# A 7x7 convolution by pairs of output rows, in 420 products instead of 588

## The chip, the cores and the metric

The kernel runs on 8 cores of one Trainium2 chip. Each core takes 2 of the 16 images, and nothing passes between cores. The metric is the device time of the slowest core in microseconds. The profile shows one execution; core 3 was its slowest core.

## The reference, cut to what matters

```python
# x: (16, 128, 60, 108);  L0_tok_W: (128, 128*7*7)
def _L0_tok_ref(x, W, b):       # unfold 7x7, stride 3, padding 3 -> (16, 720, 128*49)
    feat = unfold(x, 7, 7, 3, 3, 3, 3)          # 20 x 36 output places for each image
    return jnp.einsum('blc,hc->blh', feat, W) + b

h = _L0_tok_ref(x, L0_tok_W, L0_tok_b)
h = h + _L0_attn_ref(_layernorm(h), ...)         # 8 heads, 720 tokens, rotary q and k
h = h + _L0_ffn_ref(_layernorm(h), ...)          # attention, layernorm, 8 experts, the best one
```

The convolution is the first of three parts. An output row needs 7 input rows, and two neighbouring output rows share 4 of them. The result has to hold single precision, which is why inputs and weights are split below.

## The kernel before, in words

**Convolution.** Channels lie on the 128 partitions. An image's 20 x 36 outputs are made in two halves of 10 rows, 360 columns each, in the PSUM banks CV and O. Each of the 49 taps of a half is one step `conv_tap` (L611) of three products: high part of the weights (`wch`) by high part of the input, low part (`wcl`) by high, high by low. That is 2 images x 2 halves x 49 x 3 = 588 products. TensorE's order is written out: a running number `t` counts the 196 taps, and tables say at which `t` other work is put in: `FIRST_AT` (L108) the steps of image 0's layernorm and projections, `MAX0_AT` (L111) the row maxima of the first attention unit, 48 products over 40 taps. All matmuls pass through the helper at L605.

**Splitting.** The input comes in chunks of 10 or 11 rows, the weights in chunks of taps. `split_rows` (L1087) makes high and low parts of the input on VectorE (the first three high parts are ScalarE's); `split_weights` (L1101) makes `wcl` after ScalarE has made `wch`. The split interleaves the columns by the stride of 3, so its source steps over 3 elements. GpSimd only clears borders, fills constants (`ones`, L1400) and does `normalise`, `rest` and `low` (L1426 to L1437) of the chain that leads to `q` and `k`.

**To the attention.** The conv of a half is evacuated by ScalarE (`evac_conv`), then come mean and variance by matmul, `q`, `qp`, `k`, `kp`, `v`, three bf16 parts of `q` and `k`, and `stack_heads` (L532): 48 DMAs, six for each head, issued by SyncE in a row. `maxima` (L670) of head h waits for that head's six DMAs. VectorE takes the maximum of each (`reduce_rows`, L1148). The banks T0 to T5 are used in a ring (`slot_uses`, L287): a product waits until its bank has been read.

**Attention.** There are 8 units of 12 steps. A step makes 4 score products, 4 exponentials on ScalarE, 4 products with `v`, and in 10 of the 12 steps some of the 48 maxima of the next unit (`next_max`, L150). Experts and scattered rows follow after 423 us.

Of the kernel before, what the change touches and what calls it, by code (L numbers as in the profile page):

```python
# [30 lines left out]
CORES = 8  # L31
# [51 lines left out]
def load_of(g, t):  # L83
    return max(k for k, (of, t0, _) in enumerate(LOAD_TILES) if of == g and t0 <= t)


HROWS = HO // 2
XROWS = STRIDE * (HROWS - 1) + KH
XCOLS = (WI + 2 * PAD) // STRIDE
CHUNKS = (((0, 11), (11, 10), (21, 10)), ((27, 11), (38, 11), (49, 11)))  # L90
FIRST_ROW = (-PAD, STRIDE * HROWS - PAD)
CH = len(CHUNKS[0])
RAW_ROWS = 11
W_CHUNKS = ((0, 4), (4, 12), (12, 20), (20, 30), (30, 40), (40, TAPS))
BIG_TAPS = 40
WARM = (1, 3, 4, 2)
# [11 lines left out]
FIRST_AT = {"mean.0": 50, "var.0": 63, "q.0": 70, "qp.0": 70, "k.0": 70, "kp.0": 72, "v.0": 70, "mean.1": 104, "var.1": 115,  # L108
            "q.1": 122, "qp.1": 122, "k.1": 122, "kp.1": 127, "v.1": 132}
CONSTS_AT = 54  # L110
MAX0_AT, MAX0_TAPS = 149, 40  # L111
ROWS_AFTER = 12

# [36 lines left out]
def next_max(u, s):  # L150

    if u + 1 >= UNITS:
        return range(0), range(0)
    start, steps = MAX_STEPS[u % 2]
    n = MAXIMA - AHEAD[u]
    lo, hi = min(max(s - start, 0), steps), min(max(s + 1 - start, 0), steps)
    return range(AHEAD[u] if s == 0 else 0), range(AHEAD[u] + lo * n // steps, AHEAD[u] + hi * n // steps)


def heads_of(*maxima):  # L160

# [125 lines left out]
def slot_uses():  # L287

    table, used, ring = {}, {}, 0

    def use(name, at=None):
        nonlocal ring
        if at is None:
            at, ring = f"T{ring % RING}", ring + 1
# [52 lines left out]
def pair_no(u, s, pair):  # L347
# [6 lines left out]
    "q1": [C, C], "k1": [C, C], "v1": [C, C], "bv1": [KB, C], "o0": [C, NG, C], "o1": [C, NG, C],  # L354
    "gate_w": [C, E], "gate_b": [KB, HB, E], "key": [KB, HB, E], "b1": [C, E * FB], "b2": [SLOTS, E, C],
# [11 lines left out]
def build(nc, x, w_conv, consts, out):  # L367
    with ExitStack() as ctx:
# [45 lines left out]
        with ExitStack() as early:  # L414
# [5 lines left out]
            v_first = sb_early("v_first", [KB, NB * H * 32])  # L420
        tok_rows = [sb(f"tok_rows{i}", [KB, NB, ROW]) for i in range(B)]
# [4 lines left out]
        with ExitStack() as early:  # L426
# [19 lines left out]
        w1_tile = sb_late("w1_tile", [C, 2, FF])  # L446

# [4 lines left out]
        def x_part(hf, part):  # L452
            return x_parts[:, hf, part, :].rearrange("p (r s w) -> p r s w", s=STRIDE, w=XCOLS)


        raw_buffers = [raw[:, 0, :, :], raw[:, 1, :, :],
                       parts[:, :, :].rearrange("p a b -> p (a b)").bitcast(F32)[:, 0:RAW_ROWS * WI].rearrange(
                           "p (r w) -> p r w", w=WI)]

        def raw_use(n):  # L460

            if n <= 2:
                return n, 1
            return (n - 1) % 2, (n - 1) // 2 + 1

        def raw_and_parts(m, hf, c):

            row0, rows = CHUNKS[hf][c]
            n, r = (m * 2 + hf) * CH + c, row0 - FIRST_ROW[hf]
            src = raw_buffers[raw_use(n)[0]][:, 0:rows, :].rearrange("p r (w s) -> p r s w", s=STRIDE)  # L470
            return src, *(x_part(hf, part)[:, r:r + rows, :, 1:1 + WI // STRIDE] for part in range(2))


# [20 lines left out]
        w_in = [sem(f"w_in{c}") for c in range(len(W_CHUNKS))]  # L494
# [1109 lines left out]
```

## Time and profile before

| what | us |
|---|---|
| median of 3 runs (range) | 515.03 (514.08 to 515.92) |
| profiled execution | 514.68 |
| its span, core 3 | 512.9 |
| spans of the other cores | 503.9 to 511.0 |
| convolution on TensorE, core 3 | 15.9 to 136.8 |
| the 96 attention steps | 142.6 to 423.3 |
| TensorE busy | 461.3 (90% of the span) |
| VectorE busy | 313.4 (61%) |
| ScalarE busy | 276.4 (54%) |
| GpSimd busy | 136.4 (27%) |

Busy shares are means over parts with different limits. The modelled end of a matmul overlaps the next one, so for TensorE the distance from start to start counts, not the duration.

### The profile page before, as it was taken

Reading aid. Unit: us, or ns where it says so; the run is one execution under the profiler, and the core shown is the slowest. Engines: PE = TensorE matmul, PEld = TensorE weight load, DVE = VectorE, ACT = ScalarE, POOL = GpSimd, SP = SyncE. Lnnn points to the kernel's source line nnn. Section 1 sums busy time; section 2 is a strip of 40 time slices with the busy share of each in tenths; the row PEclk is TensorE's granted clock in tenths of the full one; section 3 lists DMA queues with packets and bytes.
Section 4 is the critical chain, followed back from the end, with each engine's and each line's share of the span. In section 5 each row is a group of like instructions: output and inputs, shape, how many; then the busy total and the mean of one; then the engine's idle time right before and its main releaser. Section 6 shows DMA issues by size and latency. Waiting matters only on the chain. (4 is left out here: it accounts for less than half of the span.)

```text
span 512.9 us, 9721 instructions; the slowest of 8 cores (503.9 to 512.9 us)
## 1 busy us (share of the span) xinstructions
PE 461.3 (90%) x3026; PEld 312.8 (61%) x3026; DVE 313.4 (61%) x687; ACT 276.4 (54%) x682; POOL 136.4 (27%) x262
## 2 busy tenths in 40 slices
PE   4999999999997999999999999999999973669993
PEld 2999999998743444445445445454555431559993
DVE  3585509177686867877688678587886142243452
ACT  5400100101363886769877778877678871434661
POOL 3030201201342510324321235112212133044543
PEclk9999999999999999999999999999999996597998
DMA  7962701133000133400235000339700014324110
GB/s 196 272 206 86 193 1 47 32 72 73 2 1 2 39 69 72 121 1 5 60 74 141 23 1 20 72 73 195 147 7 3 1 29 106 109 65 96 36 36 27
DMA packets 22852, 36.01 MB, mean 70 GB/s; under 512 B 6091, under 2 KB 17260, under 8 KB 22738
## 3 DMA queue, kind: packets, MB, share of 16 engines
q1 hardware_dynamic: 21394, 32.30, 26.4%
q0 software_dynamic: 1408, 3.09, 2.1%
q8 instruction: 26, 0.43, 0.4%
q14 instruction: 24, 0.20, 0.1%
HBM read 23.44 MB, written 6.30 MB: 58 GB/s over the span
## 5 line engine op out<-in xcount | busy, mean ns | idle before, releaser
L1153 DVE TENSOR_REDUCE rm<-ring 120x1 f32<-120x360 f32 x384 | 184.0, 526 | 60.4 <-PE ring L605 56.5
L953 ACT ACTIVATE P<-ring 120x360 f32<-120x360 f32 x384 | 151.9, 476 | 41.7 <-PE ring L605 41.0
L605 PE MATMUL ring<-big 96*120 96x360 bf16 (+1 forms) x384 | 99.4, 327 | 2.8 <-ACT P L953 1.8
L605 PE MATMUL ring<-stack_second 96*120 96x360 bf16 (+1 forms) x384 | 97.8, 329 | 3.1 <-ACT P L953 1.9
L605 PEld LDWEIGHTS ring<-stack_second 96*120 96x120 bf16 (+1 forms) x384 | 47.7, 132 | 49.5 <-issue 31.2
L605 PEld LDWEIGHTS ring<-big 96*120 96x120 bf16 (+1 forms) x384 | 48.4, 132 | 40.9 <-issue 23.3
L605 PE MATMUL O<-x_parts,wch 128*128 128x360 f32 x196 | 59.8, 368 | 0.0
L1418 POOL CAST rmp<-rm 120x6 bf16<-120x6 f32 x96 | 20.3, 211 | 131.5 <-DVE rm L1162 109.7
L605 PE MATMUL CV<-x_parts,wch 128*128 128x360 f32 x196 | 52.8, 345 | 0.0
L605 PE MATMUL O<-P,v_second 120*32 120x360 f32 x384 | 39.0, 478 | 3.5 <-ACT P L953 3.5
L985 ACT ACTIVATE P<-ring,b 128x120 f32<-128x120 f32 x104 | 29.0, 364 | 22.4 <-PE ring L605 20.1
L605 PE MATMUL O<-P,v_first 120*32 120x360 f32 x384 | 39.0, 478 | 0.4 <-ACT P L953 0.4
L1517 POOL DMA_INDIRECT out<-y_rows,tile_rows x26 | 25.8, 994 | 49.2 <-DVE y_rows L1303 36.2
L605 PEld LDWEIGHTS O<-x_parts,wch 128*128 128x128 f32 x196 | 36.5, 190 | 2.0
L605 PEld LDWEIGHTS CV<-x_parts,wch 128*128 128x128 f32 x196 | 35.9, 190 | 0.6
L605 PE MATMUL ring<-sorted_tok,w_tile 128*128 128x120 f32 x208 | 30.3, 293 | 4.9 <-DVE w_tile L1290 4.9
L605 PE MATMUL O<-x_parts,wcl 128*128 128x360 f32 x98 | 33.1, 338 | 0.0
L605 PE MATMUL CV<-x_parts,wcl 128*128 128x360 f32 x98 | 33.1, 338 | 0.0
L945 ACT ACTIVATE big<-ring 32x360 bf16<-32x360 f32 x32 | 13.1, 455 | 34.5 <-PE ring L605 34.3
L605 PEld LDWEIGHTS ring<-sorted_tok,w_tile 128*128 128x128 f32 x208 | 27.8, 208 | 5.4 <-issue 5.4
L1429 POOL TENSOR_TENSOR nx<-xc,sq 128x360 f32<-128x360 f32 x11 | 11.3, 1027 | 69.9 <-ACT sq L910 69.6
L605 PE MATMUL ring<-w,P 128*120 x208 | 28.8, 284 | 0.8 <-ACT P L985 0.7
(147 smaller groups left out, 546.7 us busy)
## 6 DMA issues: line engine op xcount, KB each, us to landing
raw<-x SPq DMA_DIRECT2D x8, 594.0 KB, 5.2
big<-parts SPq DMA_DIRECT2D x96, 45.0 KB, 2.1
stack_second<-parts SPq DMA_DIRECT2D x96, 45.0 KB, 2.1
w<-c_w SPq DMA_DIRECT2D x16, 256.0 KB, 5.2
tile_rows<-sorted_rows SPq DMA_DIRECT2D x5, 483.8 KB, 7.8
sorted_rows<-c_empty SPq DMA_DIRECT2D x1, 1935.0 KB, 21.2
raw<-x SPq DMA_DIRECT2D x3, 540.0 KB, 3.7
big<-w_conv SPq DMA_DIRECT2D x2, 640.0 KB, 9.7
```

The costliest lines, as they stand in the source:

```text
L605: return nc.tensor.matmul(out_ap, lhsT, rhs, start=start, stop=stop, skip_group_check=True, **kw)
L945: nc.scalar.activation(stack[i][SROWS:C, 0, 2 * j + e, cols(qh)], half(use)[SROWS:C, :], ACT.Copy).then_inc(read[slot(use)], 1)
L953: nc.scalar.activation(P[n % NP][:, j % 2, :], half(use)[0:KB, :], ACT.Exp, scale=SCALE).then_inc(read[slot(use)], 1)
L985: last = nc.scalar.activation(hid[tile_no(g, t) % 2][:, f, :], bank(use)[:, f * SLOTS:(f + 1) * SLOTS], ACT.Gelu_apprx_tanh, bias=K["b1"][ ...
L1153: nc.vector.tensor_reduce(rm[u % 2][:, n // 2, n % 2:n % 2 + 1], half(use)[0:KB, :], AX.X, ALU.max).then_inc(read[slot(use)], 1)
L1418: nc.gpsimd.tensor_copy(part, whole).then_inc(rowmax_part, 1)
L1429: nc.gpsimd.tensor_tensor(nx[i][:, cols(hf)], xc[:, cols(hf)], sq[:, cols(hf)], ALU.mult).then_inc(n_ready, 1)
L1517: nc.gpsimd.indirect_dma_start(out[:, :], bass.IndirectOffsetOnAxis(ap=tile_rows[g][:, t, TOKEN:TOKEN + 1].bitcast(I32), axis=0), y_rows[n ...
```

## The change

The host lays the padded input out in three row phases (row number modulo 3), and within a row in three column phases, so that every source has runs of 114 elements. For each pair of output rows, the taps of phases 1 and 2 (two taps each) take 3 products of row vectors instead of 4, those of phase 0 (three taps) 4 instead of 6. These ten are called **kinds**; a kind covers 10 row pairs, 360 columns, and 7 column taps. So there are 2 images x 10 kinds x 7 x 3 = 420 products. In a kind come first the 7 of high weights by high input, then 7 of high weights by low input, then 7 of low weights by high input.

The price is additions ahead of the products and behind them. Eight of ten kinds need a difference or sum of input rows, 1140 elements on each partition (`combine`, by VectorE for kind 0 of image 0, by GpSimd (`turn_rows`) for the other 15). Five of the ten weight groups are sums of others: two additions on VectorE (`add_weights`), three on GpSimd (`sum_weights`). ScalarE makes all high parts of input (`high_rows`) and weights (`high_weights`), VectorE all low parts (`low_rows`, `low_weights`). High and low parts of the input have 3 buffers, so `high_rows(k)` waits for the end of kind k-3. Row sums have 2 buffers. Four banks gather an image (T0 to T3, then CV, T4, T5, O), and `shared_sum`, `fold` and `conv_rows` put the output rows together.

```diff
-W_CHUNKS = ((0, 4), (4, 12), (12, 20), (20, 30), (30, 40), (40, TAPS))
-WARM = (1, 3, 4, 2)
+KINDS = (
+    (1, 0, (1, -1), 0, 0), (1, 2, (1, -1), 1, 3), (1, 1, None, 2, 1),
+    (2, 0, (1, -1), 3, 0), (2, 2, (1, -1), 4, 3), (2, 1, None, 5, 1),
+    (0, 1, (2, 1), 6, 1), (0, 2, (1, -1), 7, 2), (0, 0, (2, -1), 8, 0), (0, 3, (1, -1), 9, 3),
+)
+X_BUFFERS, T_BUFFERS = 3, 2
+WARM = (2, 3, 3)
-FIRST_AT = {"mean.0": 50, "var.0": 63, "q.0": 70, "qp.0": 70, "k.0": 70, "kp.0": 72, "v.0": 70, "mean.1": 104, "var.1": 115,
-            "q.1": 122, "qp.1": 122, "k.1": 122, "kp.1": 127, "v.1": 132}
-MAX0_AT, MAX0_TAPS = 149, 40
+FIRST_AT = {"mean.0": 73, "mean.1": 73, "var.0": 77, "var.1": 80, "q.0": 84, "qp.0": 84, "k.0": 84, "kp.0": 86,
+            "q.1": 89, "qp.1": 90, "k.1": 92, "kp.1": 93, "v.0": 96, "v.1": 98}
+MAX0_AT, MAX0_TAPS, MAX0_FIRST = 101, 30, 36
+EARLY_RING = 4
-AHEAD = (2, 0, 2, 4, 0, 3, 0, 0)
+AHEAD = (0, 0, 2, 4, 0, 3, 0, 0)
...
+                passes = ((wch, 0), (wch, 1), (wcl, 0))
+                for n in range(len(passes) * kw, len(passes) * (kw + 1)):
+                    p, at = divmod(n, KH)
+                    if n == 0:
+                        pe.wait_ge(x_high, k + 1)
+                        if m == 0:
+                            pe.wait_ge(w_high, w + 1)
...
+                    elif n == KH:
+                        pe.wait_ge(x_split, k + 1)
+                    elif n == 2 * KH and m == 0:
+                        pe.wait_ge(w_split, w + 1)
...
+            high_rows(15)
+            middle(0, 0, 0)
+            high(0, 0, 1)
+            high_rows(16)
+            middle(0, 0, 1)
+            high_rows(17)
...
+            for k in (1, 3, 4):
+                turn_rows(k)
+            sum_weights()
+            for k in (6, 7, 8, 9):
+                turn_rows(k)
+            pool.wait_ge(w_split, NK)
+            ones(0)
+            for k in (10, 11, 13, 14, 16, 17):
+                turn_rows(k)
```

The number `t` now counts 140 taps, seven for a kind. Only 36 of the first unit's maxima are made in the convolution, over 30 taps from t = 101, in a ring of four banks. The other 12 come in the first two attention steps, and the next unit's 48 in the ten after them. The small tables for the experts are loaded after the convolution.

**Order, GpSimd, the beginning.** Before, between the fill of `rmp` and the first row-maximum parts:

```order
L1397 MEMSET v_first 120x1536
L1398 MEMSET rmp 120x768
L1402 MEMSET big 32x5760
L1429 ISA
L1429 TENSOR_TENSOR nx<-xc,sq 128x360
L1435 TENSOR_TENSOR qk<-qk,parts 128x2x360
L1441 TENSOR_TENSOR parts<-qk,parts 128x2x360
```

and now (L516 is `combine`, L1642 to L1650 `sum_weights`, L1570 `ones`):

```order
L1566 MEMSET rmp 120x768
L516 ISA
L516 TENSOR_TENSOR turned<-raw 128x1140 x3
L1642 TENSOR_TENSOR big<-big,qk 128x896
L1647 TENSOR_TENSOR big<-big 128x896
L1650 TENSOR_TENSOR big<-big 128x896
L516 TENSOR_TENSOR turned<-raw 128x1140 x4
L1570 MEMSET big 32x5760
L516 TENSOR_TENSOR turned<-raw 128x1140 x6
```

Ten additions stand ahead of the fill of `big`, which stood alone, and six behind it.

**Order, TensorE, the first maxima** (`ring<-big`). Before, with the last products of CV ahead of them:

```order
L605 MATMUL CV<-x_parts,wch 128x360
L605 MATMUL O<-x_parts,wch 128x360
L605 MATMUL O<-x_parts,wcl 128x360
L605 MATMUL O<-x_parts,wch 128x360 x2
L605 MATMUL O<-x_parts,wcl 128x360
L605 MATMUL O<-x_parts,wch 128x360 x2
L605 MATMUL O<-x_parts,wcl 128x360
L605 MATMUL O<-x_parts,wch 128x360
L605 MATMUL ring<-big 120x360
```

and now, with what each waits for (kind 14 goes to O, and `ring<-v,nx` is the last projection of image 0):

```order
L675 MATMUL O<-x_parts,wch 128x360 [waits x_high]
L675 MATMUL O<-x_parts,wch 128x360 x2
L675 MATMUL ring<-v,nx 120x128 [waits T1_read,n_ready]
L675 MATMUL ring<-v,nx 120x128 x2
L675 MATMUL O<-x_parts,wch 128x360 x4
L675 MATMUL O<-x_parts,wch 128x360 [waits x_split]
L675 MATMUL O<-x_parts,wch 128x360 x4
L675 MATMUL ring<-big 120x360 [waits T2_read,stacked0]
```

The first maximum stands 12 products behind the start of kind 14, in its middle.

**Order, VectorE, the maxima** (L1302 is `reduce_rows`, L1218 `low_rows`). Before, twelve stood together:

```order
L1143 TENSOR_TENSOR v_first<-ring,bv 120x24x16
L1153 TENSOR_REDUCE rm<-ring 120x1 x12
L1162 TENSOR_TENSOR rm<-rm 120x6
```

and now the low parts of kinds 16 and 17 stand ahead of the first, and kind 18's behind the eighth:

```order
L1218 TENSOR_TENSOR x_parts<-turned,x_parts 128x1140 [waits x_turned,x_high] x2
L1302 TENSOR_REDUCE rm<-ring 120x1 [waits T2_full]
...
L1302 TENSOR_REDUCE rm<-ring 120x1 [waits T0_full]
L1302 TENSOR_REDUCE rm<-ring 120x1 [waits T1_full]
L1218 TENSOR_TENSOR x_parts<-turned,x_parts 128x1140 [waits x_turned,x_high]
L1302 TENSOR_REDUCE rm<-ring 120x1 [waits T2_full]
```

Each of these low parts waits for its high part, and that one for the end of the kind three before it.

## Rows read from the trace of the kernel before

**Rows 1.** Busy time by stretch: length, PE, PEld, DVE, ACT, POOL, PEclk, DMA share, GB/s

```profile
15.90:136.90 121.00, 121.00 (x695) 115.16 (x694) 70.05 (x92) 14.60 (x23) 17.98 (x27) 1.00 0.37 100
```

**Rows 2.** Products on tile x_parts: ns min/median/max, first and last start

```profile
L605 PE MATMUL O<-x_parts,wch x196: 330/338/610, 41.9 to 136.5; 128*128 128x360 f32 x196
```

**Rows 3.** Timeline of TensorE in the convolution: start, length, instruction

```profile
30.00 0.33 PE L605 MATMUL CV<-x_parts,wcl 128*128 128x360 f32 x1
...
30.52 0.34 PE L605 MATMUL CV<-x_parts,wcl 128*128 128x360 f32 x1
...
55.21 0.77 PE L605 MATMUL ring<-nx,qp 128*128 128x360 f32 x2
55.81 0.77 PE L605 MATMUL ring<-nx,k 128*128 128x360 f32 x2
...
130.04 0.32 PE L605 MATMUL ring<-big 96*120 96x360 bf16 x1
...
130.71 0.32 PE L605 MATMUL ring<-big 96*120 96x360 bf16 x1
```

**Rows 4.** Timeline, conversions and additions of VectorE, ScalarE and GpSimd

```profile
24.10 1.17 ACT L1006 ACTIVATE wch<-qk 128x1152 fp32r<-128x1152 f32 x1 [0.29 <-DMA qk<-w_conv]
25.30 1.36 DVE L1105 TENSOR_TENSOR wcl<-qk,wch 128x1152 fp32r<-128x1152 f32 x1
26.81 4.89 POOL L1402 MEMSET big<- 32x5760 bf16 x1 [21.77 <-DVE wcl L1105]
28.38 1.80 DVE L1099 TENSOR_TENSOR x_parts<-raw,x_parts 128x1188 fp32r<-128x1188 f32 x1
61.18 1.55 POOL L1435 TENSOR_TENSOR qk<-qk,parts 128x720 f32<-128x720 f32 x1 [7.31 <-ACT parts L934]
```

**Rows 5.** Costliest groups: busy, mean ns of one, idle before and its releaser

```profile
L1153 DVE TENSOR_REDUCE rm<-ring 120x1 f32<-120x360 f32 x384 | 184.0, 526 | 60.4 <-PE ring L605 56.5
```

**Rows 6.** Timeline of VectorE and GpSimd where both work at once

```profile
232.15 0.94 POOL L1429 TENSOR_TENSOR nx<-xc,sq 128x360 f32<-128x360 f32 x1 [5.11 <-ACT sq L910]
232.24 0.88 DVE L1162 TENSOR_TENSOR rm<-rm 120x6 f32<-120x6 f32 x1
...
260.86 0.17 DVE L1162 TENSOR_TENSOR rm<-rm 120x6 f32<-120x6 f32 x1
...
297.46 1.55 POOL L1435 TENSOR_TENSOR qk<-qk,parts 128x720 f32<-128x720 f32 x1 [0.28 <-POOL rmp L1418]
297.52 0.59 DVE L1184 SCALAR_TENSOR_TENSOR h<-CV,vecs,hc 128x360 f32<-128x360 f32 x1 [1.21 <-PE CV L605]
```

**Rows 7.** Timeline, stacking image 0's heads, and the page's DMA row

```profile
95.16 0.81 ACT L938 ACTIVATE parts<-qk 128x720 bf16<-128x720 f32 x1 [1.76 <-POOL qk L1435]
95.99 31.23 SPq L540 DMA_DIRECT2D big<-parts  x48
...
big<-parts SPq DMA_DIRECT2D x96, 45.0 KB, 2.1
```

**Rows 8.** Timeline of ScalarE at the start

```profile
8.68 1.68 ACT L1003 ACTIVATE x_parts<-raw 128x1080 fp32r<-128x1080 f32 x1 [0.36 <-DMA raw<-x]
```

**Rows 9.** TensorE in the last part, and a stretch in the columns of rows 1

```profile
452.62 1.12 PE L605 MATMUL ring<-sorted_tok,w_tile 128*128 128x120 f32 x8 [0.54 <-DVE w_tile L1290]
...
460.67 2.04 PE L605 MATMUL ring<-sorted_tok,w_tile 128*128 128x120 f32 x8 [3.83 <-DVE w_tile L1290]
...
460.00:465.00 5.00, 4.33 (x20) 4.36 (x21) 1.81 (x7) 2.08 (x8) 1.99 (x2) 0.51 0.96 206
```

**Rows 10.** Timeline of TensorE, starts of attention steps of the first unit

```profile
173.39 0.81 PE L605 MATMUL O<-P,v_first 120*32 120x360 f32 x8
...
175.85 0.81 PE L605 MATMUL O<-P,v_first 120*32 120x360 f32 x8
...
178.06 0.81 PE L605 MATMUL O<-P,v_first 120*32 120x360 f32 x8
...
179.81 0.81 PE L605 MATMUL O<-P,v_first 120*32 120x360 f32 x8 [0.18 <-ACT P L953]
```

More of the change, by code:

```diff
@@ L277, in step_uses @@
 def step_uses(u, s):
-    ahead, more = ([f"max{u + 1}.{n}" for n in some] for some in next_max(u, s))
-    rows = row_uses(*heads_in(u, s))
+    ahead, more = ([f"max{of}.{n}" for of, n in some] for some in next_max(u, s))
+    rows = [use for of, j in heads_in(u, s) for use in row_uses(of, [j])]
     order = ahead + (rows if s == 0 else [])
@@ L307, in slot_uses @@
             use(name)
-    for name in row_uses(0, first_heads(2 * B * TAPS)):
+    for name in row_uses(0, first_heads(CONV_TAPS)):
         use(name)
+    size = RING
     for u in range(UNITS):
@@ L446, in build @@
         w1_tile = sb_late("w1_tile", [C, 2, FF])
+        K |= {name: sb_late(name, shape) for name, shape in TAIL_LOADS.items()}
         P = [halves(t[0:KB, :]) for t in P_all]
         hid = [t[:, 0:FB * SLOTS].rearrange("p (f n) -> p f n", f=FB) for t in P_all[2:4]]
[L452 to L471, printed above, removed]
+        def rows_from(n, k, first, half=None):
+            r0, r1 = (0, HROWS) if half is None else (half * (HROWS // 2), (half + 1) * (HROWS // 2))
+            return raw[:, n % 2, first + 2 * r0:first + 2 * r1 - 1:2, :]
@@ new lines, in combine, with wait_rows @@
+        def combine(eng, k, half=None):
+            _, _, first, (second, sign), _, _ = kind_of(k)
+            n = load_no(k)
+            return eng.tensor_tensor(turned_of(k, half), rows_from(n, k, first, half), rows_from(n, k, second, half),
+                                     ALU.add if sign > 0 else ALU.subtract)
+        def wait_rows(eng, k):
+            n = load_no(k)
+            if n == 0:
+                for half in range(2):
+                    eng.wait_ge(first_in[half], 16)
+            else:
+                eng.wait_ge(raw_in[n % 2], 16 * ((n + 1) // 2))
@@ L474, in build, with wait_kind @@
+        def wait_kind(eng, k):
+            m, _, _, _, _, acc = kind_of(k)
+            use = f"conv{m}.{acc}"
+            if last_of_sum(k):
+                eng.wait_ge(full[slot(use)], filled(use))
+            else:
+                eng.wait_ge(kind_done, sum(not last_of_sum(n) for n in range(k + 1)))
         stack = [t[:, :].rearrange("p (s h n) -> p s h n", h=H, s=2) for t in (big, stack_second)]
@@ new lines, in fold @@
+            def fold(m):
+                shared, both = f"conv{m}.1", f"conv{m}.2"
+                if m:
+                    dve.wait_ge(rope_ready, 4 * m)
+                dve.wait_ge(read[slot(shared)], filled(shared))
+                dve.wait_ge(full[slot(both)], filled(both))
+                nc.vector.tensor_tensor(sq[:, HL:L], half(both), sq[:, 0:HL], ALU.add).then_inc(folded, 1)
+                nc.vector.tensor_tensor(xc[:, 0:HL], sq[:, 0:HL], half(both), ALU.subtract).then_inc(read[slot(both)], 1)
```

507 lines of the change are left out of this document (321 added, 186 removed).

## The prediction, made before the changed kernel ran

> **What bounds the kernel now.** Read first the busy time of the convolution as a stretch, then the timeline of TensorE inside it, then what the other engines pay for an operation of the sort that the change adds.
>
> The stretch from 15.9 to 136.9 has TensorE busy without a break at a granted clock of 1.00, and its weight loads fill 115 of 121 us [rows 1]; the last product starts at 136.5 [rows 2]. So TensorE alone sets this part. In the timeline three products, one tap, begin every 0.52 us, which is 0.174 us each; a projection of image 0 takes 0.60 from start to start; a maximum with a tap takes 0.67, so 0.15 to 0.16 of its own [rows 3]. VectorE is busy for 70 us of the 121, GpSimd for 18 [rows 1]: both have room on average. In the attention the step is bound otherwise, and the change hardly touches it.
>
> **What is removed.** 588 products become 420: 168 x 0.174 = 29.3 us. Twelve maxima leave the convolution: 12 x 0.16 = 1.9. One of four groups of row products leaves it too, about 0.5 (my estimate). From the 121.0 us of the stretch 89.3 remain if TensorE never waits.
>
> **The start.** Before, ScalarE began with the second chunk when it had landed, at 8.6 [rows 8]; three input chunks came ahead of the weights. Now the first ten rows and the next ten are of the same size, and the first weight group is behind them. The second half's difference is made by 9.4 and its high part by 10.1. The weight group should be there at 10.5 (1.6 MB at the pace of the first two chunks), and needs 0.95 us on ScalarE, so the first product starts at 11.6 instead of 15.9. Without a wait the convolution would end at 11.6 + 89.3 = 100.9, which is 35.9 us earlier. All that follows is what TensorE has to wait for.
>
> **Price of the additions.** VectorE takes 1.36 us for 1152 elements in a row, and 1.80 for 1188 when the source steps over three [rows 4]. The new sources have runs of 114. I take 1.4 for a low part of 1140 elements and 1.1 for a weight group of 896, near the first row; 1.8 is the upper end. ScalarE's 1152 took 1.17 [rows 4]: 1.2 for a high part, 0.95 for a weight group. GpSimd takes 0.94 for 360 elements and 1.55 for 720 [rows 4, 6], 0.0017 us for each element more, so 2.26 for 1140 and 1.93 for 896.
>
> **Who shares with whom.** At 232.24 VectorE's addition of 120x6 with both inputs in SBUF took 0.88 us, where the same one takes 0.17; it ended at 233.12, just after GpSimd's multiplication (232.15 + 0.94 = 233.09). At 297.52 an operation of VectorE with one input in PSUM ran beside GpSimd's subtraction in its 0.59 us [rows 6]. So a VectorE operation with two SBUF inputs and a GpSimd one exclude each other, and the waiting one needs some 0.14 less than its full time after the other's end. Every low part, every low weight group and every addition is of this sort, and so is all that GpSimd now does. The Trainium skill, SBUF — State Buffer, "SBUF: two separate sides", calls it an exclusive lock on a shared port pair, held for the whole instruction, and counts any VectorE instruction with two SBUF inputs. By that the low weights, a form no row shows at once with GpSimd, are in the queue as well. By the rows alone they could run beside it, and the sum would be 10 us lower in image 0. The same skill's GPSIMD Engine Reference, "Elementwise — side-by-side cycle accounting", states about 2.6 cycles an element; that is, as an estimate, 2.5 us for 1140 instead of 2.26.
>
> **Image 0: the shared pair is the bound.** From 11.45, when the first row sum on GpSimd ends, the pair has no gap in my walk through the four queues: ten low parts (10 x 1.3), ten low weight groups (10 x 1.02), two additions (2 x 1.0), six row sums (6 x 2.1) and three weight sums (3 x 1.8) make 43.2 us, with some ends unshared 43.7. The last low part ends at 55.1, the last low weights at 53.7. Kind 8 then ends at 55.1 and kind 9 at 58.8. TensorE alone would be there at 11.6 + 210 x 0.174 = 48.2: **10.6 us of waiting**.
>
> **Image 1 begins late.** GpSimd fills `big` for 4.89 us [rows 4] only after the last low weights (53.9 to 58.8), then sums the rows of kind 10 (to 61.3), and ScalarE makes the high part (62.6). Kind 10 starts at 62.7: **3.9 us**. The low part then waits for GpSimd's next sum (65.05), 1.2 us. The mean stands at t = 73, after 12 products, and needs both `conv_rows`. VectorE reaches those only after `fold` and the low part of kind 11, which again waits for GpSimd; they end at 69.85, TensorE stands there from 66.0: **5.2 us** together. The variance adds 0.45.
>
> **The first maximum.** Kind 13 ends at 90.7. Only then may ScalarE make the high part of kind 16 (1.2), and `middle` of half 1 (0.8, rows 7) stands behind it; it ends at 95.2. Before, the middle ended at 95.97 and 48 DMAs went out in 31.2 us, 0.65 each, landing 2.1 us later [rows 7]. So head 0 is there 95.2 + 0.1 + 4 x 0.65, a short wait for the low part (98.7), two more DMAs, + 2.1 = 101.6. TensorE stands at the maximum from 93.4: **8.2 us**; 5.4 at least, whatever the shared pair does, since ScalarE's two operations and the six DMAs need 8.1 us from the end of kind 13 and TensorE has 2.7 us of work.
>
> **Three more stops.** VectorE reduces in its order. The low part of kind 17 stands ahead of the first reduction, 18's ahead of the ninth, 19's ahead of the seventeenth; each needs the end of the kind three before. With four banks TensorE stops at maxima 4, 12 and 20, the last two right behind the kinds waited for. A stop is 1.2 + 1.4 + 0.53 [rows 5] + hops of 0.3 = 3.4; the first is 2.9. **9.6 us**. The last 21 taps are free.
>
> Sum: 100.9 + 10.6 + 3.9 + 5.2 + 0.45 + 8.2 + 9.6 = 138.8, which is 2.0 us later than now.
>
> **The clock.** After 3.83 us without work, eight matmuls took 2.04 us instead of 1.12, at a granted 0.51 over five us [rows 9], the lower of the two levels (1.2 GHz). The 8.2 us stop should do the same to the products behind it. Some 4 to 7 us at nearly double time cost 2 to 3; the two stops of 3.9 may add. I take **3**, with 0 and 8 as ends.
>
> **The attention.** Unit 0 has 12 more maxima than its own share. A step with five maxima took 2.46, one with none 1.75 [rows 10]: 0.14 a maximum, **1.7 us**. It makes its two steps without maxima into steps with them. The early cover, the chain of image 1, hides some: 0 is the lower end, 4 the upper. The experts' small loads (11 DMAs) now follow the convolution, off the path until unit 2.
>
> Total: 2.0 + 3 + 1.7 = +6.7 us on the profiled execution's 514.7, which lies 0.35 below the median of 515.03: **521.4**.
>
> **The rivals.** *The pair isn't the bound* (faster). If two-input operations of both engines ran side by side, image 0 would wait 2 us, kind 10 1.4, the mean 3, the maximum 6.7, the three stops 9.4: convolution end 123.4, plus the same 4.7, gives 506. For it: most of VectorE's operations in the trace run beside GpSimd in their normal time. Against it: the row at 232.24. It decides at about 7 us less of waiting in image 0. Chance 0.13. *It excludes, but costs less than walked*, say the low weights free or 10% off each operation: 509 to 515, at 513. Chance 0.20. *The row work costs what it did before* (1.8 on VectorE and ScalarE for a part): 3 us in image 0, 1.6 around the start of image 1, 3 at the stops, or a clock that falls two or three times: 526 to 532, at 529. Chance 0.17. *As summed*, 515.5 to 526: 0.50.
>
> **How the numbers follow.** The predicted time is that of the sum, 521.4. A range of 508 to 530 leaves out most of the first rival and a little of the third, some 0.2. About 0.3% (1.5 us) is what a measurement of this kernel can tell from no change: faster 0.28 (the first rival and three quarters of the second), same 0.09, slower 0.63.
>
> **What would show it.** In the changed kernel's trace: about 0.174 us a product where they run on; `low_rows` and GpSimd's sums lengthened by each other by up to 2 us; kind 9's end near 59; a gap of 8 us on TensorE with six DMAs in it before the first maximum; gaps of some 3 us at maxima 4, 12 and 20; a lower granted clock behind the long one; the convolution's end near 139 to 142. A convolution that ends before 130 makes the sum wrong; durations of 1.4 and 2.26 for operations that overlap would name the step.

## The result, and the profile after

| | before | after | forecast |
|---|---|---|---|
| median of the runs, us (range) | 515.47 (514.08 to 520.85) | 528.94 (528.54 to 531.48) | 521.4 |
| ratio, with its 95% interval | | 1.028 (1.024 to 1.033) | |
| first product | 15.4 | 12.2 | 11.6 |
| end of the convolution (A) | 136.5 | 143.7 | 141.8 with the clock's 3 |
| from A to the first product with `v` | 5.8 | 6.7 | together |
| unit 0, unit 1 of the attention | 42.2, 34.9 | 46.9, 36.5 | +1.7 |
| start of the last products with `v` (B) | 421.9 | 436.5 | |
| from B to the end | 86.0 | 86.3 | |

The rows from the third on are means of all eight cores, from the traces. The change made the kernel slower by 13.5 us, where 6.7 were forecast. The side was right, the size was half. By the traces, 7.2 us are lost by the end of the convolution (forecast 5.0) and 7.2 in the first part of the attention, from A to the end of unit 1 (forecast 1.7). Behind unit 1 the two kernels run alike. Times of the experiments below are medians of those runs in which no die was disturbed.

**The shared pair in image 0** came as walked. VectorE and GpSimd of the kernel after, core 5 (all rows here are of this core unless another is named; start, duration, and in brackets the idle time before it):

```profile
13.15 2.08 DVE L1225 SCALAR_TENSOR_TENSOR wcl<-big,wch 128x896 fp32r<-128x896 f32 x2
27.87 2.98 DVE L1225 SCALAR_TENSOR_TENSOR wcl<-big,wch 128x896 fp32r<-128x896 f32 x1
44.46 3.80 DVE L1218 TENSOR_TENSOR x_parts<-turned,x_parts 128x1140 fp32r<-128x1140 f32 x1
53.90 1.33 DVE L1218 TENSOR_TENSOR x_parts<-turned,x_parts 128x1140 fp32r<-128x1140 f32 x1
...
26.92 2.98 POOL L1647 TENSOR_TENSOR big<-big 128x896 f32<-128x896 f32 x1 [0.18 <-POOL big L1642]
43.91 3.15 POOL L516 TENSOR_TENSOR turned<-raw 128x1140 f32<-128x1140 f32 x1 [4.84 <-DVE x_parts L1218]
54.23 4.89 POOL L1570 MEMSET big<- 32x5760 bf16 x1 [2.46 <-DVE wcl L1225]
59.59 2.22 POOL L516 TENSOR_TENSOR turned<-raw 128x1140 f32<-128x1140 f32 x1 [0.47 <-POOL big L1570]
```

A low part takes 1.33 without a sum beside it (forecast 1.4) and 3.80 beside a sum of 3.15, since the recorded time holds the wait: it ends 1.20 after the sum. A sum takes 2.22 alone (forecast 2.26; the estimate of 2.5 beside it was too long). These answer to [rows 6]. The low weights queue too (2.98, where the two at 13.15 took 2.08 together), as the lock of the Trainium skill (SBUF — State Buffer, "SBUF: two separate sides") has it, and not as the rows alone had allowed.

**TensorE's stops** answer to [rows 3], where there were none. The longer ones from 59 on, core 5:

```profile
57.95 1.37 PE L675 MATMUL ring<-x_parts,wcl 128*128 128x360 f32 x7
63.11 3.83 PE L675 MATMUL CV<-x_parts,wch 128*128 128x360 f32 x12 [3.80 <-ACT x_parts L1006]
70.16 2.74 PE L675 MATMUL ring<-hc,mean_w 128*128 128x360 f32 x4 [3.22 <-DVE hc L1253]
102.10 0.55 PE L675 MATMUL ring<-big 96*120 96x360 bf16 x1 [7.25 <-DMA big<-parts]
109.02 0.80 PE L675 MATMUL ring<-big 96*120 96x360 bf16 x2 [1.87 <-DVE rm L1302]
118.51 0.52 PE L675 MATMUL ring<-big 96*120 96x360 bf16 x1 [3.16 <-DVE rm L1302]
129.19 0.36 PE L675 MATMUL ring<-big 96*120 96x360 bf16 x1 [3.06 <-DVE rm L1302]
```

Forecast were an end of kind 9 at 58.8 (here 59.0, mean of the cores 58.2), kind 10 at 62.7, the mean at 69.85 after 3.9 of idle time, and stops of 8.2, 2.9, 3.4 and 3.3. Each is at the instruction where it was put; the lengths come out 0.1 to 1.0 us shorter.

**The clock.** The same core by stretches (busy time and count of each engine, then the granted clock, the DMA share and GB/s); [rows 1] had 1.00:

```profile
12.60:60.00 47.40, 40.44 (x212) 38.56 (x210) 40.60 (x22) 17.29 (x19) 31.11 (x11) 0.93 0.54 175
60.00:94.85 34.85, 28.52 (x132) 24.29 (x132) 26.86 (x31) 11.98 (x14) 15.57 (x8) 0.90 0.10 35
94.85:102.10 7.25, 0.01 (x1) 0.00 (x0) 1.53 (x1) 0.80 (x1) 6.78 (x4) 0.65 0.21 43
102.10:118.50 16.40, 11.31 (x42) 9.73 (x43) 6.79 (x12) 2.31 (x2) 2.88 (x2) 0.71 0.35 73
118.50:143.90 25.40, 22.32 (x122) 20.12 (x123) 15.42 (x34) 3.24 (x6) 3.10 (x15) 0.88 0.14 29
```

It is below 1.00 in every stretch, not behind one stop alone.

### The profile page after: what moved, and what is told of

It is laid out like the page before. It is cut to its first block, busy times and chain, and to the rows that moved or that the text cites. A ratio compares the mean times of both kernels' runs of the same rounds, so it can differ in the third digit from the quotient of the medians.

```text
span 527.3 us, 9521 instructions; the slowest of 8 cores (518.3 to 527.3 us)
## 1 busy us (share of the span) xinstructions
PE 448.3 (85%) x2854; PEld 293.4 (56%) x2854; DVE 337.6 (64%) x704; ACT 295.0 (56%) x702; POOL 178.5 (34%) x270
## 4 chain that ended last, share of the span: by engine, by line
PE 29%; issue 6%; SPq 5%; DVE 5%; ACT 4%; POOL 3%; another core or an unknown queue 1%; DMA 1%; ACTq 0%; DVEq 0%; POOLq 0%
PE ring L675 15%; PE CV L675 6%; PE O L675 6%; SPq L609 5%; ACT P L1069 2%; DVE rm L1302 2%; POOL out L1736 1%; DMA stack_second<-parts 1%; DVE tok_rows L1344 1%; DVE sums L1316 1%; PE CV L859 1%; ACT P L1101 0%; POOL rmp L1586 0%; ACT qk L1038 0%
## 5 line engine op out<-in xcount | busy, mean ns | idle before, releaser
L1302 DVE TENSOR_REDUCE rm<-ring 120x1 f32<-120x360 f32 x384 | 182.7, 526 | 45.8 <-PE ring L675 42.2
L675 PE MATMUL ring<-big 128*120 128x360 bf16 (+1 forms) x384 | 102.1, 336 | 19.4 <-DVE rm L1302 8.6
L675 PEld LDWEIGHTS ring<-big 128*120 128x120 bf16 (+1 forms) x384 | 49.6, 135 | 60.8 <-issue 28.1
L1218 DVE TENSOR_TENSOR x_parts<-turned,x_parts 128x1140 fp32r<-128x1140 f32 x16 | 34.5, 2155 | 28.8 <-ACT x_parts L1006 28.0
L516 POOL TENSOR_TENSOR turned<-raw 128x1140 f32<-128x1140 f32 x15 | 37.8, 2519 | 42.5 <-DVE x_parts L1218 32.5
L675 PE MATMUL ring<-x_parts,wch 128*128 128x360 f32 x196 | 46.9, 384 | 5.6 <-DVE x_parts L1218 5.2
L675 PEld LDWEIGHTS ring<-x_parts,wch 128*128 128x128 f32 x196 | 38.0, 213 | 9.2 <-DVE x_parts L1218 6.8
L1736 POOL DMA_INDIRECT out<-y_rows,tile_rows x26 | 25.8, 993 | 49.4 <-DVE y_rows L1452 36.4
L1006 ACT ACTIVATE x_parts<-turned 128x1140 fp32r<-128x1140 f32 x15 | 17.1, 1148 | 44.6 <-PE ring L675 18.9
L675 PEld LDWEIGHTS ring<-w,P 128*120 128x120 f32 x208 | 26.1, 193 | 1.5 <-issue 1.5
L1449 DVE TENSOR_TENSOR y_rows<-ring,b 120x128 f32<-120x128 f32 x26 | 7.6, 292 | 29.5 <-PE ring L675 23.2
L1618 POOL TENSOR_TENSOR on<-o_sb,sums 128x360 f32<-128x360 f32 x14 | 13.2, 946 | 33.7 <-ACT sums L1083 27.7
```

The lines of the kernel that those rows point to most:

```text
L516: return eng.tensor_tensor(turned_of(k, half), rows_from(n, k, first, half), rows_from(n, k, second, half), ALU.add if sign > 0 else ALU.s ...
L675: return nc.tensor.matmul(out_ap, lhsT, rhs, start=start, stop=stop, skip_group_check=True, **kw)
L1006: last = nc.scalar.activation(x_part(k, 0), source(k), ACT.Copy)
L1218: nc.vector.tensor_tensor(x_part(k, 1), source(k), x_part(k, 0).bitcast(F32), ALU.subtract).then_inc(x_split, 1)
L1302: nc.vector.tensor_reduce(rm[u % 2][:, n // 2, n % 2:n % 2 + 1], half(use)[0:KB, :], AX.X, ALU.max).then_inc(read[slot(use)], 1)
L1449: nc.vector.tensor_tensor(out_rows[:].unsqueeze(1), bank(use)[0:SLOTS, 0:C].unsqueeze(1), K["b2"][:, bass.ds(picked[g, t], 1), :], ALU.add ...
```

## The experiments

All numbers of stages are means of eight cores. B is the cleanest measure, since the end of the kernel scatters by several us between the cores of one run.

| run | A | A to first `v` | units 0, 1 | B | time | ratio (95%) |
|---|---|---|---|---|---|---|
| changed kernel | 143.7 | 6.7 | 46.9, 36.5 | 436.5 | 528.9 | 1.028 (1.024 to 1.033) |
| e1 small sums | 123.0 | 6.7 | 46.8, 36.5 | 416.8 | 510.4 | 0.989 (0.980 to 0.997) |
| e2 fills | 127.0 | 6.7 | 46.6, 36.5 | 419.6 | 513.9 | 0.996 (0.992 to 1.001) |
| e3 ones late | 136.0 | 6.7 | 46.9, 36.5 | 428.9 | 522.3 | 1.011 (1.003 to 1.020) |
| e5 low later | 131.9 | 6.7 | 47.5, 36.5 | 425.7 | 519.5 | 1.007 (1.002 to 1.013) |
| e6 maxima at 112 | 126.3 | 11.1 | 48.6, 36.5 | 425.8 | 517.5 | 1.003 (0.998 to 1.008) |
| e7 own 48 | 135.8 | 9.6 | 42.9, 35.4 | 427.1 | 520.6 | one run |
| e8 ones late, 112 | 118.9 | 11.0 | 48.0, 36.6 | 417.4 | 510.2 | 0.990 (0.983 to 0.996) |
| e9 ones late, 109, 48 | 126.0 | 10.7 | 44.2, 35.4 | 419.2 | 512.6 | 0.993 (0.988 to 0.998) |
| e10 sums on VectorE | 135.4 | 6.7 | 47.1, 36.5 | 428.4 | 522.7 | two runs |
| e11 by taps | 143.0 | 6.7 | 46.9, 36.4 | 436.0 | 531.8 | 1.028 (1.021 to 1.035) |
| e12 e8, rows first | 117.0 | 11.3 | 47.2, 36.5 | 414.9 | 508.2 | 0.986 (0.982 to 0.989) |
| e13 e12, e10 | 108.4 | 11.0 | 47.4, 36.5 | 406.7 | 500.6 | two runs |
| e15 the same | 108.5 | 11.0 | 47.9, 36.7 | 407.0 | 502.4 | 0.975 (0.968 to 0.982) |
| e14 busy in the stop | 140.8 | 6.6 | 47.0, 36.3 | 432.9 | 526.9 | 1.022 (1.017 to 1.027) |
| e16 e13 at 109 | 111.8 | 7.2 | 47.8, 36.5 | 406.1 | 498.2 | 0.965 (0.960 to 0.970) |

In unit 0 some cores of five of these traces ran at a lower granted clock than the rest, 0.79 to 0.87 against 0.96 to 1.00: cores 2 to 5 of e6, 2 and 3 of e7, 0 and 1 of e8, 0 to 3 of e9, 2 and 3 of e15. Without these cores unit 0 takes 46.9, 42.2, 47.2, 42.2 and 47.0, and B is 423.7, 425.9, 416.7, 417.3 and 406.2.

**Is it the pair?** Two runs take GpSimd's row sums away, one by making them short, one by putting something of their length that reads nothing in their place. Fifteen kinds then multiply wrong rows, mostly zeros, so these two runs show waits and times, not a right result.

```diff
-                combine(nc.gpsimd, k).then_inc(x_turned, 1)
+                nc.gpsimd.memset(turned_of(k)[:, 0:1, 0:8], 0.0).then_inc(x_turned, 1)
```

and in e2

```diff
-                combine(nc.gpsimd, k).then_inc(x_turned, 1)
+                nc.gpsimd.memset(turned_of(k).bitcast(BF16), 0.0).then_inc(x_turned, 1)
```

> GpSimd's fifteen row sums become fills of 8 columns in a buffer cleared at the start (so fifteen kinds get wrong input rows; the weight sums stay). Pair theory (low parts, low weights and GpSimd's additions exclude each other and this queue sets image 0): low_rows take 1.33 to 1.4 us almost everywhere, kind 9 ends at 50 to 52 instead of 59, kind 10 starts right behind it instead of at 63.1, the wait at the mean falls by 2 or more; the stop of 7 at the first maximum and the three of 2 to 3 behind it stay. Convolution end near 129, time 512 to 516. Rival (the conversions or the loads bound image 0, whoever shares): kind 9 ends at 57 or later, time above 523.

> GpSimd's fifteen row sums become fills of the same buffer with 2280 bf16 zeros, 2.0 us each instead of 2.2 (so fifteen kinds get zeros as input rows; all waits stay). Pair theory (it is two reading engines that exclude each other): a fill, which reads nothing, lengthens no VectorE operation, low_rows take 1.35, and kind 9 ends at 50 to 53 as with the small fills; time 512 to 517. Rival (the 2.2 us that a kind's rows spend on GpSimd is a serial step of the chain, sum, high part, low part, and that sets the pace): kind 9 ends at 56 to 58, time 523 to 527. If a fill excludes too, low_rows still reach 3 us and nothing changes.

In e1 kind 9 ends at 50.1, in e2 at 50.9, against 58.2. In e2 a fill of 2.00 us covers a whole low part, which takes its time alone:

```profile
38.23 2.00 POOL L1631 MEMSET turned<- 128x2280 bf16 x1 [0.82 <-DVE x_parts L1218]
38.80 1.34 DVE L1218 TENSOR_TENSOR x_parts<-turned,x_parts 128x1140 fp32r<-128x1140 f32 x1
40.06 1.08 DVE L1225 SCALAR_TENSOR_TENSOR wcl<-big,wch 128x896 fp32r<-128x896 f32 x1
```

So some 7 us of image 0 (58.2 against 50.9) are the exclusion itself, and neither GpSimd's length nor the order of the queues. That zeros are multiplied is not what does it: in e10, next, the rows are right and kind 9 ends at 50.0. By the Trainium skill (the section named above) a VectorE operation with two SBUF inputs contends only with a GpSimd operation that reads SBUF; the trace agrees, 1.34 us beside a fill and 3.80 beside a sum. The convolution ended at 123.0 in e1, 6 us before the forecast of 129: image 1 gains as well, where GpSimd's sums no longer hold up the low parts. What the zeros do for the clock there was not tried apart.

**If they take turns, why two engines?** VectorE makes the sums of image 0 itself (its own order: each sum well ahead of its kind).

```diff
+            def turn_rows(k):
...
+                combine(nc.vector, k).then_inc(x_turned, 1)
...
-            for k in (1, 3, 4):
-                turn_rows(k)
-            sum_weights()
...
-            for k in (6, 7, 8, 9):
-                turn_rows(k)
```

> The changed kernel, but VectorE makes the seven row sums and three weight sums of image 0 that GpSimd made; GpSimd is idle until it fills big. Pair theory: since the two engines take turns anyway, handing GpSimd's 2.1 us and 1.8 us operations to VectorE at 1.35 and 1.1 makes the queue shorter, not longer: 38 us instead of 43. Kind 9 ends at 50 to 54 instead of 59, image 1 starts at 57 to 60 instead of 63.1; time 521 to 525 (5 to 8 us below the changed kernel). Rival (the engines help each other, overlap is worth something): VectorE alone has more work than before, kind 9 ends at 59 or later, time above 528.

Kind 9 ends at 50.0, kind 10 starts at 54.1, and B is 8.1 us earlier. VectorE's groups from 10 to 55 (count, busy, mean ns):

```profile
L1218 DVE TENSOR_TENSOR x_parts<-turned,x_parts 128x1140 fp32r<-128x1140 f32 x9 | 13.0, 1439 | 8.0 <-ACT x_parts L1006 8.0
L1225 DVE SCALAR_TENSOR_TENSOR wcl<-big,wch 128x896 fp32r<-128x896 f32 x9 | 9.7, 1086 | 0.0
L516 DVE TENSOR_TENSOR turned<-raw 128x1140 f32<-128x1140 f32 x7 | 9.4, 1343 | 0.7 <-DMA raw<-x 0.7
```

A sum takes 1.34 us there and 2.2 on GpSimd. Work given to the slower of two engines that exclude each other makes the queue longer.

**The fill of `big`.** It moves behind the sums of kinds 10 and 11.

```diff
-            ones(0)
-            for k in (10, 11, 13, 14, 16, 17):
+            for k in (10, 11):
+                turn_rows(k)
...
+            ones(0)
+            for k in (13, 14, 16, 17):
```

> The fill of big (4.89 us) stands behind the row sums of kinds 10 and 11 instead of ahead of them. Walk theory: kind 10 starts at 59.5 to 61 instead of 63.1, since its sum now runs at 52 to 55 beside VectorE's last low weights, and may delay the end of kind 9 by up to 2.2; convolution and time 2 to 4 us earlier: 525 to 527. Rival (the fill was cover for something else, the mean's wait grows by what kind 10 gains): kind 10 earlier, kind 11 not, time within 1 us of the changed kernel.

Kind 10 starts at 58.8, 3.1 us earlier than in the changed kernel, but B gains 7.6. The fill had also pushed GpSimd's sums of kinds 11, 13 and 14 onto VectorE's low parts of 10, 11 and 12. Now it stands there itself and holds nobody up: the low parts of 11 and 12 take 1.35 and 1.34 instead of 3.00 and 2.93, and kind 13 ends 7.2 us earlier (83.9 for 91.1). VectorE, e3 and then the changed kernel:

```profile
61.91 1.35 DVE L1218 TENSOR_TENSOR x_parts<-turned,x_parts 128x1140 fp32r<-128x1140 f32 x1 [2.47 <-ACT x_parts L1006]
64.06 1.34 DVE L1218 TENSOR_TENSOR x_parts<-raw,x_parts 128x1140 fp32r<-128x1140 f32 x1
```

```profile
66.18 3.00 DVE L1218 TENSOR_TENSOR x_parts<-turned,x_parts 128x1140 fp32r<-128x1140 f32 x1
69.98 2.93 DVE L1218 TENSOR_TENSOR x_parts<-raw,x_parts 128x1140 fp32r<-128x1140 f32 x1
```

**The stops at the maxima.** e5 moves three low parts; e6 moves the maxima (the low parts stay where they were).

```diff
-            low_rows(17)
             for n in range(MAX0_FIRST):
                 reduce_rows(0, n)
-                if n == 7:
+                if n == 11:
+                    low_rows(17)
+                elif n == 19:
                     low_rows(18)
-                elif n == 15:
+                elif n == 27:
                     low_rows(19)
```

and in e6

```diff
-MAX0_AT, MAX0_TAPS, MAX0_FIRST = 101, 30, 36
+MAX0_AT, MAX0_TAPS, MAX0_FIRST = 112, 27, 36
```

> low_rows(17), (18), (19) stand behind the reductions 11, 19 and 27 instead of ahead of 0, 8 and 16. Order theory: the stop at the first maximum stays at 7.2, the three stops at maxima 4, 12 and 20 (1.9, 3.2 and 3.1 us, with a lower clock behind them) go: 8 to 10 us, convolution end near 135, time 518 to 521. Rival (three input buffers set the pace there: the high part waits for the kind three before, and the low part then comes too late for its own kind): stops of 1 to 2 us appear at the second pass of kinds 17 to 19, time 523 to 526.

> The 36 early maxima start at t = 112 instead of 101, over 27 taps (MAX0_AT, MAX0_TAPS). In the changed kernel TensorE stood 7.25 us with 11 taps of work (5.7 us) behind the stopped instruction. Order theory: that work covers the transfers, the first stop shrinks to about 1.5 us; kinds 14 and 15 end earlier, so the parts of 17 to 19 are there when VectorE comes to them, and the three stops at maxima 4, 12 and 20 go; the clock is not lowered there (3 to 4 us); VectorE's 36 reductions pace the end and give 2 us back. Convolution end near 128 instead of 143.7, time 511 to 515. Rival (the chain of q and k itself is what is late and moves with TensorE's other work, or the stops come back because maxima are now denser): convolution end above 134, time above 519.

In e5 the first stop is 7.24 as before, the other three are gone but for one of 0.33, and A is 11.8 us earlier: the 8.1 us of the stops, and 3.7 more. These go with the clock: on core 5 the granted clock is 0.90 from 103 to 133, and TensorE is busy for 29.6 us there, where the changed kernel has 0.71 and 0.88 in its last two stretches and 33.6 us for the same work. In e6 the first stop shrinks to 2.73 (core 7), and A is 17.4 us earlier, yet B only 10.7 and the time 11.4, short of the 14 to 18 expected. Of the rest, 4.4 us are in the column behind A: the third head's maxima now end with the convolution, and their row parts are late. The 1.7 us more in unit 0 are of the four cores at a lower clock; without them B gains 12.9. TensorE of e6, core 7:

```profile
102.39 0.36 PE L675 MATMUL ring<-big 96*120 96x360 bf16 x1 [2.73 <-DMA big<-parts]
128.39 0.78 PE L675 MATMUL ring<-minus,rmp 120*32 120x120 bf16 x6 [2.65 <-POOL rmp L1586]
129.52 1.48 PE L675 MATMUL ring<-big 128*120 128x360 bf16 x4 [0.34 <-ACT big L1061]
```

**What a stop costs in clock.** TensorE works through the first stop, on products that the maximum overwrites.

```diff
+                if (u, n) == (0, 0):
+                    for _ in range(38):
+                        mm(half(use).rearrange("p (r w) -> p r w", w=WO), wch[:, 0, :], x_part(14, 0)[:, :, 0:WO])
                 if n % (2 * HB) == 0:
                     pe.wait_ge(stacked[h], (chain_no(i, a) + 1) * STACK_IN)
```

> The changed kernel with 38 products of the size of the convolution's (6.6 us at full pace) into the bank of the first maximum, ahead of its wait for the transfers; the maximum overwrites them. TensorE waits as long as before but works in the meantime. Clock theory (the stop lowers the granted clock for what follows, and that was mis-sized): from 102 the three products of a tap take 0.52 us instead of 0.90, up to the next stop; the first four maxima with their taps take 2.7 us instead of 4.9, and conv end and time come 2 to 4 us earlier: 525 to 527. Rival (the slow pace there is not the stop's, but comes of the transfers or of the maxima between the products): pace and time as in the changed kernel, or later.

Core 2 of e14, then core 5 of the changed kernel, each with its stretch behind the stop as in the rows on the clock. Three products and a maximum take 0.67 us in the one, 1.20 in the other; the granted clock is 1.00 and 0.50, the upper and the lower of the two levels (2.4 and 1.2 GHz):

```profile
92.62 6.64 PE L675 MATMUL ring<-x_parts,wch 128*128 128x360 f32 x38
100.00 0.36 PE L675 MATMUL ring<-big 96*120 96x360 bf16 x1 [0.73 <-DMA big<-parts]
101.38 0.32 PE L675 MATMUL ring<-big 96*120 96x360 bf16 x1
101.41 0.81 PE L675 MATMUL O<-x_parts,wcl 128*128 128x360 f32 x3
102.06 0.32 PE L675 MATMUL ring<-big 96*120 96x360 bf16 x1
105.28 0.95 PE L675 MATMUL ring<-big 96*120 96x360 bf16 x2 [2.40 <-DVE rm L1305]
105.80 1.33 PE L675 MATMUL ring<-x_parts,wch 128*128 128x360 f32 x3
...
99.90:105.20 5.30, 2.88 (x16) 2.46 (x16) 1.76 (x3) 1.15 (x1) 0.42 (x2) 1.00 0.37 73
```

```profile
104.55 0.50 PE L675 MATMUL ring<-big 96*120 96x360 bf16 x1
104.62 1.33 PE L675 MATMUL O<-x_parts,wcl 128*128 128x360 f32 x3
105.75 0.50 PE L675 MATMUL ring<-big 96*120 96x360 bf16 x1
...
102.10:107.15 5.05, 5.05 (x16) 4.34 (x16) 0.00 (x0) 1.16 (x1) 0.25 (x1) 0.50 0.35 73
```

Kind 13 ends at 91.1 in both, A comes 2.9 us earlier, B 3.6, and the time is 2.0 less (526.9 for 528.9). So this one stop costs in clock what was forecast for all of them.

**The attention.** e7 gives unit 0 its 48 early maxima back; its low parts are late as in e5, with which it is compared.

```diff
-MAX0_AT, MAX0_TAPS, MAX0_FIRST = 101, 30, 36
+MAX0_AT, MAX0_TAPS, MAX0_FIRST = 101, 38, 48
-AHEAD = (0, 0, 2, 4, 0, 3, 0, 0)
+AHEAD = (2, 0, 2, 4, 0, 3, 0, 0)
-MAX_STEPS = ((OWN_STEPS, 10),) + ((1, 10), (0, 10)) * 4
+MAX_STEPS = ((0, 10),) + ((1, 10), (0, 10)) * 4
```

> All 48 maxima of the first unit in the convolution (38 taps from 101), the attention's table of maxima as in the kernel before; the low parts 17 to 19 behind reductions 9, 17 and 27, so e5_low_later is what it is compared with. Theory (the twelve moved maxima and their row products delay image 1's chain and fill steps that were short): unit 0 falls from 46.6 or 47.9 to 42.2 us, unit 1 from 36.4 to 34.9, the gap between convolution and first step by 1; the convolution takes 2 to 3 us more. Net 4 to 5 us less than e5_low_later: 512 to 516. Rival (the attention's start is longer for another reason, the small loads or the fill of the second stack behind the convolution): unit 0 stays above 45, and the time is 2 us above that of e5_low_later.

Units 0 and 1 fall by 4.6 and 1.1, so the twelve moved maxima are what lengthened them. But A is 3.9 later and the piece behind it 2.9 longer, where only 2 to 3 in all were expected: B is 1.4 later, not 4 to 5 earlier. On the six cores at the full clock unit 0 is back at 42.2, as before the change, and B is still 0.2 later. Their price is paid on either side.

**Together.** e8 is e3 with e6. e9 is e3 with 48 maxima over 31 taps from 109 and low parts 18 and 19 behind reductions 7 and 19.

> e3_ones_late and e6_max_at_112 together. If the two stops are separate places on one path, the gains add (6 and 14 to 16): convolution end near 122, time 506 to 509. If the earlier start of image 1 is lost again in the chain of q and k: the time of e6_max_at_112, 511 to 515.

> e3_ones_late, and all 48 maxima in the convolution over 31 taps from 109, with low parts 18 and 19 behind reductions 7 and 19. A stop of 3 us at the first maximum; VectorE's 48 reductions (25.4 us) are longer than the 31 taps (23.3 us with the maxima) and pace the end. Theory: convolution end 126 to 128, unit 0 back at 42.2 and unit 1 at 34.9: time 504 to 508, faster than both kernels by 7 us or more. Rival (VectorE's queue makes the last rows late): the gap ahead of unit 0 grows by 3 or more, and the time is that of e8_ones_and_112 or above.

e8 adds up in A (118.9, even below 122), not in time: 510.2, 4 us of which lie behind A, as in e6. e9 is not faster than e8: 2.4 us behind in time, with intervals that overlap, and 0.6 in B without the cores at a lower clock. That is the rival's side. e12 puts `conv_rows` of image 0 ahead of `low_rows(11)`, e13 adds e10, and e15 is e13 once more.

```diff
-            low_rows(11)
             conv_rows(0, 0)
             conv_rows(0, 1)
+            low_rows(11)
```

> e8_ones_and_112 with conv_rows of image 0 ahead of the low part of kind 11 on VectorE, which the mean waits for. Theory: the stop at the mean (in the changed kernel kind 10 took 11.2 us instead of 3.6) falls by about 3 us, and the chain of q and k starts as much earlier: time 2 to 4 us less than e8_ones_and_112. Rival (the low part of kind 11, then late, makes the same stop at kind 11's second pass, or the stop only moves to the first maximum): time within 1 us of e8_ones_and_112.

> e12_rows_first and e10_sums_on_vector together: image 0 without the pair's queue, the fill late, rows first, maxima at 112. If each term is a separate piece of one path: convolution end 110 to 114, time 498 to 503, 2 to 3% below the kernel before. If TensorE's lower clock or the tail of row maxima gives it back: 505 to 510.

> The kernel of e13_all once more, for an interval beside the kernel before. If the five terms are each a separate piece: 499 to 502 us, ratio 0.968 to 0.977. If e13_all drew a good run: 503 to 507.

e12 gains 2.5 us in B (1.8 without the two slower cores of e8), the low end of the 2 to 4 expected: the stop at the mean is gone, and with it the slow pace of the four mean products. Core 5 of e8, then of e12 (the changed kernel's row at 70.16 has 2.74):

```profile
62.54 2.30 PE L675 MATMUL ring<-hc,mean_w 128*128 128x360 f32 x4 [2.39 <-DVE hc L1253]
```

```profile
60.93 2.39 PE L675 MATMUL CV<-x_parts,wch 128*128 128x360 f32 x12
63.15 1.48 PE L675 MATMUL ring<-hc,mean_w 128*128 128x360 f32 x4
```

e13 takes another 8.2 from B, as much as e10 had alone. The terms are pieces of one path. Last, the maxima once more:

```diff
-MAX0_AT, MAX0_TAPS, MAX0_FIRST = 112, 27, 36
+MAX0_AT, MAX0_TAPS, MAX0_FIRST = 109, 26, 36
```

> e13_all with the 36 early maxima from t = 109 over 26 taps instead of from 112 over 27, so that the last of them stands at 134, not 138. The gap between the convolution and the first attention step, 9.8 to 11.5 us in e13_all against 6.7 in the changed kernel, comes of the third head's maxima, whose row parts (GpSimd) and rows (ScalarE) end behind the convolution. Theory: the gap falls to 7 to 8, the stop at the first maximum grows by 1.5, net 1 to 2.5 us less than e13_all: 498 to 500. Rival (the transfers of the heads, 0.65 us each, set the pace of the maxima from the first on): stops of more than 1 us appear ahead of the second and third head, and the time is that of e13_all or above.

The piece behind A falls from 11.0 to 7.2, as expected; the first stop is 4.8 us (core 5), and of the gain B keeps under 1 us (406.1, against 406.7 and 407.0), less than the 1 to 2.5 expected, though the time fell by 2.4 and 4.2. TensorE of e16:

```profile
86.36 0.56 PE L675 MATMUL ring<-big 96*120 96x360 bf16 x1 [4.79 <-DMA big<-parts]
112.81 0.49 PE L675 MATMUL ring<-minus,rmp 120*32 120x120 bf16 x6 [0.42 <-POOL rmp L1619]
```

e16 is the fastest measured, 3.5% below the kernel before (3.0 to 4.0). It has the same 420 products.

**The order by parts.** e11 takes the other half of the change back: products tap by tap.

```diff
-                passes = ((wch, 0), (wch, 1), (wcl, 0))
+                passes = ((wch, 0), (wcl, 0), (wch, 1))
...
-                    p, at = divmod(n, KH)
+                    at, p = divmod(n, len(passes))
```

> The changed kernel with the products of a kind in the order of the kernel before (for each tap high by high, low weights, low input), so a kind needs its low parts 1.2 to 2.4 us earlier. Theory (the order by parts hides at most the seven products ahead of the low input, and only where the low part comes last): kinds 2, 4, 5 and 10 start or go on 1.2 us later, some of it regained in the pair-bound stretch; convolution end 145 to 148, time 530 to 534. Rival (the order by parts is what makes the conversion chain bearable): every kind waits, convolution end above 153, time above 537. Rival (no effect, the pair is behind everything): within 1 us of the changed kernel.

B differs by 0.5 us, A by 0.7, and the ratio is the same: the rival without effect. A kind does start with a stop for its low part (kind 10, core 5: 61.15, then 1.65 us until 63.46), and kind 9 ends 1.3 us later (59.5), but kind 10 starts no later for it (62.0, against 61.9), since its high part is what comes last by either order.

## Why the prediction was half right

- *TensorE bounds the kernel before, and 168 products are worth 29.3 us.* Right. The first product came at 12.2 for 11.6.
- *Image 0: the pair is the bound, 10.6 us of waiting.* Right, in mechanism (e1, e2) and size (58.2 for 58.8). Its first rival is refuted. Of the third, the 1.8 us for a part are refuted by 1.33. The 1.93 us for a weight sum do not follow from the slope beside them, which gives 1.85; the walk used 1.8, so nothing hangs on it.
- *Image 1 begins late, 3.9, 1.2, 5.2 and 0.45.* Right in place and size (63.11, 70.16). That the price of the fill is 7.6 us, not 3.9, was not seen: the low part's wait for the next sum and part of the mean's belong to it.
- *The first maximum, 8.2.* 7.25 were measured, but a reason given for it is wrong: it was not the high part of kind 16 that `middle` of half 1 waited for. That ended at 94.48, and ScalarE then stood until GpSimd's subtraction of 93.61 ended:

```profile
93.34 1.14 ACT L1006 ACTIVATE x_parts<-turned 128x1140 fp32r<-128x1140 f32 x1
95.21 0.80 ACT L1054 ACTIVATE parts<-qk 128x720 bf16<-128x720 f32 x1 [0.72 <-POOL qk L1603]
...
93.61 1.56 POOL L1603 TENSOR_TENSOR qk<-qk,parts 128x720 f32<-128x720 f32 x1 [1.71 <-ACT parts L1050]
```

- *Three more stops, 9.6.* Right in kind, 8.1 in size (e5 took them away).
- *The clock, 3 with 0 and 8 as ends.* This term failed by its size. On core 5 the mean stood 0.3 us late, and A (143.9) 5.1 later than the 138.8 without the clock, though the four stops between were together 2.5 shorter: some 7.3 us are left for the clock and small things. The first stop alone cost about 3 (e14), the three behind it 3.7 (e5), and the one at the mean over 1 (2.74 for 1.48). That adds up to nearly 8 by runs that were made apart. The step gave [rows 9]'s effect to one stop, and nothing to the others, of which it said that two "may add".
- *The attention, 1.7, with 0 and 4 as ends.* This step failed most: 7.2. It priced a maximum by TensorE's own time, 0.14 [rows 10], and held image 1's chain to be cover. It is the path there. Unit 0's third step took 6.07 us instead of 4.12 (core 5, core 3 before), the largest part of the 4.4 us that unit 0 is longer there; the eighth and tenth took 0.9 each more. The third waits for that chain, and `rows` stands ahead of the chain's logarithm on ScalarE:

```profile
158.67 0.82 ACT L1061 ACTIVATE big<-ring 32x360 bf16<-32x360 f32 x2 [0.93 <-PE ring L675]
159.52 0.56 ACT L1024 ACTIVATE sq<-CV,vecs 128x360 f32<-128x360 f32 x1
160.22 0.84 PE L675 MATMUL CV<-nx,q 128*128 128x360 f32 x2 [1.43 <-ACT sq L1024]
```

  e7 shows that the maxima are the cause of the longer units, 5.7 us of them, and the third step takes 4.12 again. That `rows` ahead of the logarithm is what makes that step long is read from these rows and was not tried apart. The 0.9 us more between A and the first product with `v` came back in none of the runs, and its cause stays open.

So the 6.7 forecast, 4 more for the clock, 5.5 more for the attention and 2.5 less in the stops come to 13.7, where the slowest core's time moved by 13.5 and B, as a mean of the cores, by 14.6. The time of the third rival, 529, came out, but by its half on the clock and by a term that no rival had.

## What to carry to other kernels

When two engines exclude each other, add their times, and give the work to the faster one: moving ten additions from GpSimd to VectorE took 8 us off a kernel whose VectorE was already the one waited for. Price a stop of TensorE twice, once for its length and once for the lower clock that can follow it, and price a moved small operation by what stands behind it in its engine's queue, not by its own duration. Fewer products are worth something only once the new work is well placed: 420 products ran 2.8% slower than 588 in one arrangement and 3.5% faster in another.

## What the runs showed that was not expected

- A stop of 2.40 us was followed by the lower clock level (e14, the row at 105.28; three products and a maximum then took 1.20 us, and the granted clock was 0.62 to 107.50), one of 3.06 us was not (the changed kernel at 129.19; three products and a maximum then took 0.67, and it was 1.00 to 134.00). A stop's length alone does not tell.
- A fill on GpSimd of 4.89 us cost VectorE nothing while it ran, and 7.6 us by what it pushed back.
- The order by parts, half of the change, was worth nothing that can be measured here (1.028 with and without it).
